# Layer norm folded into the query projection: transposed x, a centred weight, and rows of 1/std in the first attention of a two-layer network

## The diff under test

The host also hands in x with tokens and features exchanged (`x_T`). The queries are computed from it: x_T is multiplied by a row of 1/std, spread over the partitions (`rstd_rows`), on GpSimd, and the mean is taken out of the weight once (`centre`: each column of Wq less its mean over the features). The 1/std, which arise with tokens on partitions, are written to DRAM and read back as rows. The transposes and their copies are gone. The offset row is no longer a matmul: it goes to DRAM once, and for each sequence a DMA issued by GpSimd adds it to the resident rows of x (`add_bias`). The small arithmetic of variances and 1/std moves from VectorE to GpSimd, and the statistics ahead are spread in another way: two tiles in each half from h = 3 to h = 22, where there were four from h = 3 to h = 12. The order of the loads at the start is another one.

```diff
-GROUPS_X = ((0,), (1, 2), (3, 4, 5), (6, 7, 8, 9, 10), (11, 12, 13, 14, 15))
-X_LOAD = tuple(b if b < 4 else 2 + b // 2 for b in range(B))
-X_LOADS = X_LOAD[-1] + 1
+GROUPS_X = ((0,), (1,)) + tuple((b, b + 1) for b in range(2, B, 2))
 GROUP_OF = {b: n for n, bs in enumerate(GROUPS_X) for b in bs}
-STATS_AT = {0: (3, 4), 1: (5,), 3: (6,), 4: (7,), 5: (8,), 6: (9,), 7: (10,), 8: (11,), 9: (12,), 10: (13,), 11: (14,), 12: (15,)}
-VARIANCES_AT = {1: 2, 7: 3, 12: 4}
-ROOTS_AT = {2: 2, 8: 3, 13: 4}
+STATS_AT = {0: tuple(range(2 * TPB, 4 * TPB)), 1: tuple(range(4 * TPB, 5 * TPB)), 2: tuple(range(5 * TPB, 6 * TPB))}
+STATS_AT.update({h: (2 * h + 18, 2 * h + 19) for h in range(3, 2 * B - 9)})
+VARIANCES_AT = {0: 2, 2: 3, **{4 * n - 10: n for n in range(4, len(GROUPS_X))}}
+ROOTS_AT = {h + 1: n for h, n in VARIANCES_AT.items()}
+XT = 4
...
-    yield from (("keys", 0, 0), ("keys", 1, 0), ("values", 0), ("values", 1), ("turn", 0, 0), ("turn", 0, 1), ("query", 0, 0))
+    yield from (("keys", 0, 0), ("keys", 1, 0), ("values", 0), ("values", 1), ("query", 0, 0))
     for n in range(B + 2):
         if n < B:
             yield "query", n, 1
-        if n + 1 < B:
-            yield "turn", n + 1, 0
-            yield "turn", n + 1, 1
...
-    normed = region(2, TPB, D)
-    h_t = region(2, KC, S)
+    x_t = region(XT, KC, S)
+    rstd_rows = region(2, S)
+    mean_ones = region(P)
...
+                def load_x_t(b):
+                    sp.dma_start(x_t[:, b % XT], io["x_T"][b].rearrange("(k p) s -> p k s", p=P)).then_inc(x_t_loaded[b % XT], 16)
+
+                def write_rows(group):
+                    sp.wait_ge(s["terms"], group + 1)
+                    sp.dma_start(io["rstd_spill"].rearrange("(u p) -> p u", p=P)[:, tiles_of(group)], g.rstd[:, tiles_of(group)],
+                                 allow_slow_non_contiguous=True).then_inc(s["rows_written"], 16)
+                    sp.wait_ge(s["rows_written"], 16 * (group + 1))
+
+                def load_rows(b):
+                    row = io["rstd_spill"].rearrange("(b a s) -> b a s", b=B, a=1)[b]
+                    sp.dma_start(rstd_rows[:, b % 2], row.to_broadcast([P, S])).then_inc(rows_loaded[b % 2], 16)
...
+                load_x(0)
+                load_x(1)
                 sp.dma_start(wk[:, :, :], io["L0_xattn_Wk"].rearrange("(k p) n -> p k n", p=P)).then_inc(loaded["keys"], 16)
...
+                context = io["ctx_T"].rearrange("(k p) n -> p k n", p=P)
+                sp.dma_start(ctx_t[:, :, 0:S], context[:, :, 0:S]).then_inc(loaded["keys"], 16)
+                load_x_t(0)
+                sp.dma_start(wq[:, :, :], io["L0_xattn_Wq"].rearrange("(k p) n -> p k n", p=P)).then_inc(loaded["query"], 16)
+                sp.dma_start(g.query_bias[:, :], io["L0_xattn_bq"].rearrange("(k p) -> p k", p=P), allow_slow_non_contiguous=True).then_inc(loaded["query"], 16)
+                write_rows(0)
+                load_rows(0)
+                load_mask(0)
                 sp.dma_start(wv[:, :, :], io["L0_xattn_Wv"].rearrange("(k p) n -> p k n", p=P)).then_inc(loaded["wv"], 16)
+                load_x_t(1)
+                write_rows(1)
+                load_rows(1)
+                load_x(2)
+                load_x(3)
...
+                load_x_t(2)
+                sp.dma_start(ctx_t[:, :, S:], context[:, :, S:]).then_inc(loaded["context"], 16)
+                load_x(4)
+                load_x(5)
+                sp.wait_ge(s["out_dve"], 1)
+                sp.dma_start(io["bias_spill"], g.bias_tile[0:1, :]).then_inc(s["spilled"], 16)
+                write_rows(2)
+                sp.wait_ge(s["scaled"], 2)
+                load_rows(2)
                 load_mask(2)
-                for b in range(4, B):
+                load_x_t(3)
...
+                for b in range(6, B):
                     load_x(b)
...
+                    if b + 1 < B:
+                        wait_task(sp, "query", b - 3, 1)
+                        load_x_t(b + 1)
+                    if b == GROUPS_X[GROUP_OF[b]][0]:
+                        write_rows(GROUP_OF[b])
+                    sp.wait_ge(s["scaled"], 2 * (b - 1))
+                    load_rows(b)
...
-                def norm(b, tiles):
-                    if b >= 2:
-                        wait_task(pool, "turn", b - 2, 1)
-                    pool.wait_ge(s["terms"], GROUP_OF[b] + 1)
-                    for t in tiles:
-                        u = TPB * b + t
-                        nc.gpsimd.tensor_scalar(normed[:, b % 2, t, :], g.res[:, u, :], g.rstd[:, u:u + 1], g.shift[:, u:u + 1],
-                                                ALU.mult, ALU.add).then_inc(s["normed"], 1)
+                    nc.gpsimd.memset(g.ones_blocks[KEYS * e:KEYS * (e + 1), HD * e:HD * (e + 1)], 1.0).then_inc(s["zeroed"], 1)
+                    pool.wait_ge(s["zeroed"], e + 3)
+
+                def scale(b, k):
+                    pool.wait_ge(x_t_loaded[b % XT], 16 * (b // XT + 1))
+                    pool.wait_ge(rows_loaded[b % 2], 16 * (b // 2 + 1))
+                    nc.gpsimd.tensor_tensor(x_t[:, b % XT, k], x_t[:, b % XT, k], rstd_rows[:, b % 2], ALU.mult).then_inc(s["scaled"], 1)
+
+                def add_bias(b):
+                    pool.wait_ge(s["stats"], GROUP_OF[b] + 1)
+                    if b == 0:
+                        pool.wait_ge(s["spilled"], 16)
+                    nc.gpsimd.dma_start(out=g.res[:, TPB * b:TPB * (b + 1), :], in_=bc(io["bias_spill"].to_broadcast([P, D]), 1, TPB),
+                                        accum_op=ALU.add).then_inc(g.biased, 16)
 
                 def residual(n, half):
+                    pool.wait_ge(g.biased, 16 * min(n + 2, B))
                     wait_out(pool, "project", n, half)
                     rows = g.res[:, TPB * n + 2 * half:TPB * n + 2 * half + 2, :]
                     nc.gpsimd.tensor_tensor(rows, rows, y[:, half], ALU.add).then_inc(s["residual"], 1)
...
+                def variance(group):
+                    at = tiles_of(group)
+                    pool.wait_ge(s["stats"], group + 1)
+                    chain(nc.gpsimd.tensor_tensor(g.shift[:, at], g.stats[:, at, 1], g.stats[:, at, 4], ALU.subtract))
+                    chain(nc.gpsimd.tensor_tensor(g.shift[:, at], g.shift[:, at], g.shift[:, at], ALU.mult))
+                    chain(nc.gpsimd.tensor_scalar(g.shift[:, at], g.shift[:, at], 0.25, EPS, ALU.mult, ALU.add))
+                    chain(nc.gpsimd.tensor_tensor(g.var[:, at], g.stats[:, at, 2], g.stats[:, at, 5], ALU.add))
+                    chain(nc.gpsimd.tensor_scalar(g.var[:, at], g.var[:, at], 1.0 / D, None, ALU.mult))
+                    nc.gpsimd.tensor_tensor(g.var[:, at], g.var[:, at], g.shift[:, at], ALU.add).then_inc(s["var"], 1)
+
+                def terms(group):
+                    at = tiles_of(group)
+                    pool.wait_ge(s["std"], group + 1)
+                    chain(nc.gpsimd.tensor_tensor(g.shift[:, at], g.rstd[:, at], g.rstd[:, at], ALU.mult))
+                    chain(nc.gpsimd.tensor_tensor(g.shift[:, at], g.shift[:, at], g.var[:, at], ALU.mult))
+                    chain(nc.gpsimd.tensor_scalar(g.shift[:, at], g.shift[:, at], -0.5, 1.5, ALU.mult, ALU.add))
+                    nc.gpsimd.tensor_tensor(g.rstd[:, at], g.rstd[:, at], g.shift[:, at], ALU.mult).then_inc(s["terms"], 1)
+
+                chain = Chain(pool, s["steps"])
+                for group in range(2):
+                    variance(group)
+                    terms(group)
+                for b in range(2):
+                    for k in range(KC):
+                        scale(b, k)
                 for n in range(B + 2):
                     for half in range(2):
+                        h = 2 * n + half
+                        if h in ROOTS_AT:
+                            terms(ROOTS_AT[h])
+                        if h and (h + 3) // 2 < B:
+                            scale((h + 3) // 2, (h + 3) % 2)
                         if n >= 2:
                             residual(n - 2, half)
-                        if n + 2 < B:
-                            norm(n + 2, (0, 1) if half == 0 else (2, 3))
+                        if half and n < B:
+                            add_bias(n)
+                        if h in VARIANCES_AT:
+                            variance(VARIANCES_AT[h])
...
-                def turn(n, k):
-                    b = bank()
-                    pe.wait_ge(s["normed"], TPB * (n + 1))
-                    for t in range(TPB):
-                        last = nc.tensor.transpose(ps[:, b, P * t:P * (t + 1)], normed[:, n % 2, t, P * k:P * (k + 1)], g.ident32[:, :])
-                    last.then_inc(s["task"], 1)
+                def centre():
+                    pe.wait_ge(loaded["query"], 32)
+                    pe.wait_ge(s["means"], 1)
+                    for k in range(KC):
+                        last = nc.tensor.matmul(ps_v[:, 0:D], mean_ones, wq[:, k, :], start=(k == 0), stop=(k == KC - 1))
```

(118 more changed lines are left out.)

21 lines of the change are left out of this document (1 added, 20 removed).

## The computation

```python
def _layernorm(x, axis=-1, eps=1e-05):
    m = jnp.mean(x, axis=axis, keepdims=True)
    v = jnp.var(x, axis=axis, keepdims=True)
    return (x - m) / jnp.sqrt(v + eps)

q = _split_heads(decoder_input @ Wq + bq)
k = _split_heads(encoder_output @ Wk + bk)
v = _split_heads(encoder_output @ Wv + bv)
score = jnp.einsum('bhqd,bhkd->bhqk', q, k) / jnp.sqrt(jnp.float32(K))
score = score * mask
score = jnp.where(score == 0, jnp.float32(-1000000000.0), score)
align = jax.nn.softmax(score, axis=-1)
ctx = jnp.einsum('bhqk,bhkd->bhqd', align, v)
...
return ctx @ Wo + bo
...
x = x + _L0_xattn_ref(_layernorm(x, axis=-1), ctx_1024, mask_Bx1xSxS2_fk0, ...)
x = x + _L0_ffn_ref(_layernorm(x, axis=-1), ...)
x = x + _L1_xattn_ref(ctx_1024, ctx_1024, _layernorm(x, axis=-1), mask_Bx1xSxS2_ik1, ...)
x = x + _L1_ffn_ref(_layernorm(x, axis=-1), ...)
```

## Where the time went without the edit

| | |
|---|---|
| median of 3 runs | 880.01 us (879.68 to 881.33) |
| the profiled execution | 879.59 us |
| its span on the slowest core | 877.8 us |
| TensorE, whole span | 653.0 us busy (74%) |
| VectorE, whole span | 668.2 us (76%) |
| ScalarE, whole span | 504.2 us (57%) |
| GpSimd, whole span | 205.4 us (23%) |
| loads of x, 512 KB each, issue to landing | 10.1 us median |

### One profiled run, no edit

The page is one execution under the profiler, slowest core; times in us unless marked ns, Lnnn a source line. Parts: engine busy times, 40 slices in busy tenths (PEclk is TensorE's granted clock), DMA queues, the critical chain, the costliest instruction groups (busy, mean ns, idle before and its releaser), DMA issues. The chain is left out here.

```text
span 877.8 us, 10998 instructions; the slowest of 8 cores (870.2 to 877.8 us)
## 1 busy us (share of the span) xinstructions
PE 653.0 (74%) x3736; PEld 341.2 (39%) x3736; DVE 668.2 (76%) x1125; ACT 504.2 (57%) x713; POOL 205.4 (23%) x205
## 2 busy tenths in 40 slices
PE   3689999999999942766666652993628935999996
PEld 1334344434444421322232222532516822566563
DVE  1597899877778848999999995576547564788886
ACT  2366776667667632868899984583146443443441
POOL 2313233232332137999300002000010100000000
PEclk9799999999999975999999996897858956999999
DMA  6920030100103215212100000001000003111101
GB/s 179 294 85 25 1 97 13 49 13 16 33 25 120 73 29 175 97 60 84 48 1 1 0 1 24 1 1 52 19 24 1 2 2 100 45 55 55 55 1 48
DMA packets 31503, 43.92 MB, mean 50 GB/s; under 512 B 4433, under 2 KB 25298, under 8 KB 31186
## 3 DMA queue, kind: packets, MB, share of 16 engines
q1 hardware_dynamic: 31250, 42.64, 15.9%
q0 software_dynamic: 192, 0.52, 0.2%
HBM read 28.47 MB, written 14.68 MB: 49 GB/s over the span
## 5 line engine op out<-in xcount | busy, mean ns | idle before, releaser
L1583 PE MATMUL psum<-w_gu,ffn_in_h 128*128 128x512 f16 x384 | 97.9, 395 | 61.3 <-ACT ffn_in_h L1669 44.2
L1679 ACT ACTIVATE ffn_x<-psum 128x1536 f16<-128x1536 f32 x64 | 94.5, 1476 | 25.3 <-DVE ffn_in_fold L1816 22.1
L2304 PE MATMUL psum<-res,moe_w 128*128 128x512 f16 x408 | 96.0, 387 | 16.7 <-DVE moe_w L2354 16.7
L1040 DVE SCALAR_TENSOR_TENSOR wide<-wide 128x1024 f32<-128x1024 f32 x64 | 78.8, 1232 | 2.2
L737 POOL TENSOR_TENSOR res<-res,front_y 128x512 f32<-128x512 f32 x32 | 41.1, 1284 | 168.3 <-ACT front_y L930 168.3
L1583 PEld LDWEIGHTS psum<-w_gu,ffn_in_h 128*128 128x128 f16 x384 | 33.8, 101 | 117.5 <-ACT ffn_in_h L1669 51.8
L1503 POOL TENSOR_SCALAR res<-res,rstd,shift 128x256 f32<-128x256 f32 x64 | 76.4, 1208 | 0.0
L1037 DVE SCALAR_TENSOR_TENSOR wide<-psum,wide 128x1024 f32<-128x1024 f32 x44 | 53.6, 1218 | 18.7 <-issue 16.2
L784 PE MATMUL psum<-wide,front_wq 128*128 128x512 f32 x128 | 66.5, 643 | 1.3 <-ACT wide L917 0.8
L944 ACT ACTIVATE wide<-wide 128x1024 f32<-128x1024 f32 x64 | 64.5, 1056 | 0.4
L2304 PEld LDWEIGHTS psum<-res,moe_w 128*128 128x128 f16 x408 | 40.5, 100 | 60.1 <-DVE moe_w L2354 16.8
(11 more groups left out here) (305 smaller groups left out, 1220.5 us busy)
## 6 DMA issues: line engine op xcount, KB each, us to landing
res<-x SPq DMA_DIRECT2D x16, 512.0 KB, 10.1
h_spill<-res SPq DMA_DIRECT2D x32, 256.0 KB, 2.4
moe_raw<-expert_cols SPq DMA_DIRECT2D x17, 384.0 KB, 3.3
wide<-mask0T SPq DMA_DIRECT2D x22, 128.0 KB, 3.9
front_mask_rows<-mask SPq DMA_DIRECT2D x4, 512.0 KB, 4.8
k_spill<-keys SPq DMA_DIRECT2D x1, 2048.0 KB, 7.3
v_spill<-values SPq DMA_DIRECT2D x1, 2048.0 KB, 12.2
front_mask<-mask0T SPq DMA_DIRECT2D x10, 128.0 KB, 2.6
```

Source lines behind the costliest of these rows:

```text
L1040: nc.vector.scalar_tensor_tensor(t, t, 0.0, t, ALU.is_equal, ALU.subtract).then_inc(s["filled"], 1)
L1583: last = nc.tensor.matmul(g.psum[:, 3 * j + b, :], h16[:, n % 2, k, j, :], w_gu[:, 0, k, S * b:S * (b + 1)], start=(k == 0), stop=(k == KC ...
L1679: nc.scalar.activation(x[:, n % 2, j, GATE:UP + 1, :].rearrange("p m n -> p (m n)"), banks, ACT.Abs, scale=1.0 / WS)
L2304: last = nc.tensor.matmul(g.psum[:, 2 * (u % 2) + q, :], w[:, x % WBUF, a, at:at + INTER], h_t[:, b, k, c * S:(c + 1) * S], start=(k == 0 ...
```

## On the chip

The kernel now needs 28.6% more time.

The kernel takes 1133.3 us (median of four runs, 1129.0 to 1155.6) where the kernel before takes 879.9 us (four runs): 1.286 times as long, with a 95% interval of 1.282 to 1.290. That is 253 us more, where 27 us less was forecast.

The account below looks back on a forecast made before the run. VectorE was to pace the loop up to the twelfth sequence, about 15.3 us each against 17.1, then TensorE. 12 x 1.8 + 4 x 2.4 = 31 us gained, 4 us taken back: 853 us, 8 in 10 between 844 and 868.

Parts of the forecast that it names:

- What bounds the loop without the two DMA paths: Loop over sequences: TensorE falls to about 14.6 us; VectorE sets the pace up to the twelfth, about 15.3 us, TensorE after.
- The price of the two DMA paths: 1/std trip: only within the 4 us taken back and the start's 2 us either way; accumulating DMA: no term, only the rival.
- 4 us taken back: Deducted from the 31 us gain: nearly full engines wait for each other; first 1/std rows share a queue with x.
- a start that might gain or lose 2 us: Kernel start: transposes go, but a trip through DRAM comes in; 2 us either way.
- the sum: Gain over the sixteen sequences of the loop: 12 x 1.8 + 4 x 2.4 = 31 us.
- the rival: Loop: accumulating DMA holds GpSimd or makes next x_T late; 18 us per sequence, 14 us longer, 894 us; slower: chance 0.08.
- GpSimd stays far from full: GpSimd swaps the normalising for two products the size of its 1.27 us addition and stays far from full.

## Afterwards

### Why the prediction was wrong

The main cause of the measured 253 us is how two transfers touch DRAM, not how long any engine computes. The first is the 1/std, 32 KB in all, written as 8,192 single numbers of 4 bytes. Each write kept SyncE's queue for 11 to 19 us, and the row for the next product was late. With the write laid out in pieces of 16 or 32 bytes, and the offset row as a matmul, the kernel took 884 us; with single numbers it took 973 us. The second is the offset row: for every sequence, one row of 1 KB in DRAM was read 512 times. With that source exchanged for 512 different rows and nothing else, the whole change took 1013 us in place of 1133, and without the written 1/std 862 us in place of 958. The two hinder each other: against a kernel with neither (the offset row as a matmul, the rows read from an input, 863 us), the trip of the 1/std alone costs 110 us, the DMA of the offset row alone 95 us, both together 271 us.

Point by point:

- **What bounds the loop without the two DMA paths: right.** The prediction said that the transposes and the offset matmuls leave TensorE's row, and that a sequence would take about 15.3 us in place of 17.1, with VectorE the pace up to the twelfth sequence. With the offset as a matmul and no written 1/std, it took 15.2 us, with TensorE busy 158.4 and VectorE 150.5 of 160 us. So the time of a sequence was right, and VectorE was near full, but TensorE, which there still had the offset matmuls, was the fuller one. With rows of x in place of the offset, added by a DMA of 512 different rows, a sequence took (289.6 - 53.1) / 15 = 15.8 us, start included, and VectorE was the fuller one: 155.1 of 160 us. That kernel took 862 us, so taking the offset matmuls off TensorE as well gained nothing that a run shows.
- **The price of the two DMA paths: this is the step that failed.** The forecast gave one a small term and the other none. The trip of the 1/std through DRAM stood in 4 us taken back, which were for the engines' waits for each other and for the first rows of 1/std, sharing a queue with 5 MB of x, and in a start that might gain or lose 2 us. There was no row of a 4-byte write to go by. But the kernel before loads 1 KB of bias in single numbers of 4 bytes, and these loads took 3.2 to 9.2 us from issue to landing, partly behind other loads, so a trip that consists of such pieces was not to be had for nothing. Alone the trip costs 110 us: the first mask operation comes at 48.1 us with it and at 29.7 us without (35.0 us in the kernel before), and it paces the loop behind that. The accumulating DMA had no term in the sum at all, only a place in the rival, and alone costs 95 us. The place in the queue was priced too low as well. In the kernel with neither path GpSimd waited 19.7 us for the row of the fourth sequence, as these lines of SyncE's queue and of GpSimd's timeline show:

```profile
48.79 16.29 SPq L676 DMA_DIRECT2D res<-x  x10
...
67.08 0.97 SPq L686 DMA_DIRECT2D wide<-mask0T  x1
```

```profile
80.73 2.48 POOL L760 TENSOR_TENSOR wide<-wide 128x512 f32<-128x512 f32 x2 [19.73 <-DMA wide<-mask0T]
```

  Ten loads of x, 5 MB, are issued over 16 us, the row behind them at 67.1 us, and GpSimd can go on at 80.7 us. The fourth sequence starts 28.7 us after the third. So this kernel gains 17 us and not 27: its mask operations run over 258.3 us (29.7 to 288.0), where 270.2 us were needed before (35.0 to 305.2), though 16 sequences at 15.2 us are only 243 us, and 5 of the 17 us come from the earlier start.
- **GpSimd stays far from full: right as busy time, and no help.** In the changed kernel it is busy 22.9 of 100 us. What counts is that it works in order: while it waits for a landing it neither adds a projection nor scales x_T, and ScalarE and VectorE stop behind it: VectorE waited 202 us between 40 and 500 us for its additions. Its products took 1.54 us each, not 1.27.
- **The rival, a slower kernel, had half of the mechanism, not the size, and too small a chance.** It said that the accumulating DMA holds GpSimd, or comes so late that the next x_T is late, and priced this at 18 us for each sequence and 894 us. It was 29.4 us, of which the row of 1/std has a large part: without the written 1/std it was 22.4 us. The prediction took 18 us without a bound from a row, and the rival had no slow write in it. The loads of x, 512 KB, had 10.1 us from issue to landing, and one landing waited for in each sequence would have been enough to doubt the chance of 0.08 for a slower kernel.
- **The accumulation itself is not to blame,** and neither, mainly, is the wait right behind the issue. A plain copy from the one row took 973 us, where the accumulation took 958. With each addition waiting only for its own sequence's DMA the kernel took 952 us against 958 without the written 1/std, and 1054 against 1133 us with it: part of the loss with both paths, none to speak of with one.

The Trainium skill says in "DMA: Bandwidth & Descriptors", Specifications, that transfers below 512 B are read, modified and written back. The slow 4-byte writes are in line with it, but the writes of 16 and 32 bytes are below that bound too and landed in a median of 3.4 us (1.9 to 13.8), so here the number of pieces or their size below the bound set the price. No run tells these two apart. The Trainium skill says in "DMA: Bandwidth & Descriptors", Rules for kernel authors, to issue a DMA early and to wait for its semaphore late. Waiting later gained 79 us with both paths, and nothing measurable without the written 1/std (952 against 958 us). There the later wait was filled by slower landings, 21.5 us in place of 15.3 us in the median, and by waits for the rows.

### What to carry to other kernels

Count the pieces and the distinct addresses of a DMA, not its bytes alone: 2 or 4 KB in 4-byte pieces kept the queue for 11 to 32 us in these kernels, and 512 KB read from one row landed in 15.3 us, where 512 KB from different rows took 6.2 us. When a small transfer is put between engines that work in order, give its landing a price from a row of the same kind, and ask what stands ahead of it in the queue. When DMAs are slow, compare the busy share of the DMA engines with the GB/s of the same stretch before moving waits: 0.72 for 90 GB/s with the one-row source, against 0.25 for 80 GB/s with neither path, told more than the table of waits.

### What the runs showed of the hardware

- Reading one 1 KB row of DRAM 512 times took a median of 15.3 us to land (10.1 to 25.8), 512 different rows 6.2 us, with the same queue, size and adding. This is without the written 1/std. With it in that loop, loads of x_T landed in 10.5 us, with the 512 different rows in 6.6 us, with neither in 3.9 us; in the slower loop of the whole change it was 4.9 us. Whether a bank of the DRAM, the cores side by side, or a source that the kernel wrote itself make it slow was not tried.
- A plain copy and an accumulation of the same 512 KB land alike: medians of 15.7 and 15.3 us.
- From the issue of a write of 512 or 1,024 numbers of 4 bytes to the load that waits for it pass 11 to 19 us in the changed kernel, 16 to 23 us in the one with the offset as a matmul, and up to 32 us in the whole change where each addition waits only for its own sequence's DMA (285.0 to 317.0 us). Also another DMA in flight slowed: the accumulating one from different rows landed in 10.4 us with such writes about, in 6.2 us without.
- VectorE's operation with two operands in SBUF, and GpSimd's with two, delay each other. The group of VectorE takes 1.23 us each before, and in the kernel with 512 different rows and no written 1/std 1.50 us:

```profile
L1084 DVE SCALAR_TENSOR_TENSOR wide<-wide 128x1024 f32<-128x1024 f32 x64 | 95.7, 1495 | 2.2
```

  Timeline of that kernel: the operation that starts while the other engine is at work is the one that becomes longer (1.61 us and 2.35 us).

```profile
153.31 1.28 POOL L772 TENSOR_TENSOR res<-res,front_y 128x512 f32<-128x512 f32 x1
154.06 1.61 DVE L1084 SCALAR_TENSOR_TENSOR wide<-wide 128x1024 f32<-128x1024 f32 x1
...
161.87 1.22 DVE L1084 SCALAR_TENSOR_TENSOR wide<-wide 128x1024 f32<-128x1024 f32 x1
161.89 2.35 POOL L772 TENSOR_TENSOR res<-res,front_y 128x512 f32<-128x512 f32 x1 [4.77 <-DMA res<-x]
```

  The Trainium skill, "SBUF — State Buffer", section "SBUF: two separate sides", says that such a pair of operations takes a shared pair of ports in turn, each for its whole length. The trace agrees: VectorE's first operation here ends 1.08 us after the end of GpSimd's (155.67 and 154.59 us), and GpSimd's second ends 1.15 us after the end of VectorE's (164.24 and 163.09 us), which is nearly the length that each has alone, 1.22 and 1.27 us. VectorE's group is busy 95.7 - 78.8 = 17 us longer over the loop. Its mask operation, which reads one of its two operands from PSUM, takes 1.22 us before and 1.21 us in this kernel.
